# Row maxima sent by SyncE instead of ScalarE, with the score stacks loaded one group further ahead in SyncE's order

## The chip, the cores and the metric

One Trainium2 chip, one of its cores. The time is that of one execution on the device, in microseconds; of several timed runs the median is given. Beside them stands one execution recorded by the hardware profiler, from which all rows below come.

## The reference

Two transformer-like layers on x of 8 batches x 512 tokens x 128 features. Only the first half of the first layer, the attention, is touched by the change:

```python
h = _layernorm(x) * (1 + ca) + sa
q = split_heads(h @ Wq.T + bq)              # 16 heads of 8
k = split_heads(h @ Wk.T + bk)
v = split_heads(h @ Wv.T + bv)
q_lr = einsum('bhtd,hdr->bhtr', q, Wq_lsr)   # rank 32
k_lr = einsum('bhtd,hdr->bhtr', k, Wk_lsr)
scores = einsum('bhir,bhjr->bhij', q_lr, k_lr) / sqrt(32)
scores = where(causal_mask, -inf, scores)
y = softmax(scores) @ v
x = x + ga * (y @ Wo.T + bo)
```

Behind it come a mixture of experts, then a layer with a recurrent mixing and small per-channel networks. They are the same in both kernels.

## The kernel before

The kernel is written engine by engine: each engine (SyncE, GpSimd, TensorE, ScalarE, VectorE) has its own instruction list, and semaphores order them. Four stages follow each other: setup, attention, experts, mixing. The change lies in the attention stage, some 40 to 460 us.

**Tiling.** A batch has 16 heads, taken 4 at a time: 8 batches x 4 = 32 groups (GROUPS, line 452). Each engine runs `group(q)` for q = 0 to 33 (line 487). LAG = 2 (line 451): while the first pass over the scores (unit 1) runs for group q, the second pass (unit 2) runs for group q - 2. With g1 = q % 4 other work is spread over the groups: layer norm and the transposes of the next batch at g1 = 0, its q and k projections at g1 = 1, output at g1 = 2, its v projection at g1 = 3.

**Score stacks.** q and k are each split into three bfloat16 parts by GpSimd (`split`, line 644), stored to DRAM by SyncE (`store_parts`, line 561), and loaded back as stacks of 72 rows, Qs and Ks, in five slots (`load_qk`, line 576). One group's load is six transfers of 96 KB (line 574). Before issuing, it waits until unit 2 of the group five earlier is done (slot free), until the batch's parts are stored, and until all earlier loads have landed.

**Two passes.** Unit 1 (TensorE line 740, six units) makes the scores, and VectorE takes each row's maximum (line 1067). The negated maxima are split in three as well (`split_maxima`, line 1086), turned by TensorE (`turn_maxima`, line 813), copied by ScalarE into nmT (`copy_maxima`, line 946), and sent by a transfer into rows 72 to 74 of the slot of Qs (`move_maxima`, line 951). Unit 2 (line 759, ten units u = 0 to 9) makes the transposed scores with the maxima subtracted by these rows; ScalarE takes the exponential (line 999); `pv` (line 787) multiplies with v. Unit 2 of group t needs `nm_moved` of group t, that is the transfer made during group t + 1, at the start of group t + 2.

**Order of the work around the change.** TensorE follows a string, `ORDER = "22P122S122S122S122S11"` (line 460): 1 and 2 are units, P is `pv`, S a slot for other work. Unit 2 number u waits for exponential u - 2, since there are two banks. ScalarE's `group(q)` (line 987) runs exponential u and then what hangs on u: `copy_maxima` after u = 3, `move_maxima` after u = 4, the normalisation of line 973 (`norm_f(0)`) also after u = 4 in certain groups of g1 = 3, `copy_y` after u = 1. SyncE's `group(q)` (line 585) runs ahead of the other engines as far as its waits allow: the next x (line 529), the store of the parts, the load of group q + 1, the gates' rows (lines 534 and 538), the normed rows (line 547), a clearing of DRAM (line 552).

Of the kernel before, what the change touches and what calls it, by code (L numbers as in the profile page):

```python
# [32 lines left out]
NPART = 3  # L33
STACK = NPART * NPART * DH
MAX_ROW = STACK
# [13 lines left out]
SLOTS = 5  # L49
# [12 lines left out]
def wait(eng, sem, value):  # L62

    if not (isinstance(value, int) and value <= 0):
        eng.wait_ge(sem, value)
# [304 lines left out]
def attention(nc, a, sb, sem, ps, x_tok, rows, log, ident, identb, neghalf, mod, col, WqP, WkP, WvT, WoT, bcols,  # L370
# [25 lines left out]
    nmT = [sb(f"nmT{p}", [NPART * HG, T], BF16) for p in range(2)]  # L396
# [31 lines left out]
    qk_loaded, nm_moved = sem("qk_loaded"), sem("nm_moved")  # L428
# [7 lines left out]
    nm_chain, nm_filled, nm_copied = sem("nm_chain"), sem("nm_filled"), sem("nm_copied")  # L436
# [15 lines left out]
    GROUPS = NG * B  # L452
# [19 lines left out]
    def x_bank(t, u):  # L472

        if t >= GROUPS - LAG:
            return WIDE[(N2 * (t - (GROUPS - LAG)) + u) % len(WIDE)]
        return X2[u % 2]
# [10 lines left out]
    def groups(group):  # L487

        for q in range(GROUPS + LAG):
            group(q)  # L490

    def projected(q):

        return q // NG + 1 if q // NG + 1 < B else None

    def yn_batch(q):

        return (q - 7) // NG if q >= 7 and (q - 7) % NG == 0 else None
# [5 lines left out]
    def due(q, later):  # L504

        return next((b for b in range(B) if ends_at(b) + later == q), None)
# [18 lines left out]
    with nc.Block() as block:  # L525

        @block.sync
        def _(sp):
            def load_x(b):

                sp.wait_ge(x_loaded, 16 * b)
                sp.dma_start(x_tok[:, b], a["L0_attn_x"][b].rearrange("(n p) f -> p n f", p=P)).then_inc(x_loaded, 16)

            def store_gates():
                sp.wait_ge(bc_copied, 1)
                sp.dma_start(bc_dram.rearrange("b k d -> (b k) d"), rowsb[:]).then_inc(bc_stored, 16)

            def load_gates(b):

                if b >= RING_BC:  # L540
                    sp.wait_ge(u_chain, 2 * (b - RING_BC + 1))
                sp.wait_ge(bc_stored, 16)
                wait(sp, bc_loaded, 16 * b)
                src = bc_dram[b:b + 1, 0:NEAR, :].rearrange("o k d -> o (k d)").to_broadcast([P, NEAR * D])
                sp.dma_start(bc[:, b % RING_BC].rearrange("p k d -> p (k d)"), src).then_inc(bc_loaded, 16)

            def store_normed(b):
                sp.wait_ge(nt_ready, b + 1)
                wait(sp, nt_stored, 16 * b)
                sp.dma_start(nT_dram[b], nT[b % 2][:]).then_inc(nt_stored, 16)  # L550

            def clear(z):
                sp.wait_ge(zero_ready, 1)
                sp.dma_start(sorted_in[z * ZT * P:(z + 1) * ZT * P, :].rearrange("(p n) f -> p n f", p=P),
                             zeros[:]).then_inc(zeroed, 16)

            def store_part(k, par):

                sp.dma_start(parts_out[par][k].rearrange("s r t -> r s t"), part[:, k, :, :]).then_inc(parts_stored, 16)

            def store_parts(b):
                sp.wait_ge(split_chain, 2 * SPLITS * (b + 1))
                wait(sp, qk_loaded, LOADS * NG * (b - 1))
                for k in range(2):
                    store_part(k, b % 2)

            def load_slots(k, t):

                b, g = divmod(t, NG)
                flat = parts_out[b % 2][k].rearrange("s (d h) t -> d s (h t)", h=H)[:, :, g * HG * T:(g + 1) * HG * T]  # L570
                for i in range(NPART):
                    slot_rows = slice(NPART * DH * i, NPART * DH * (i + 1))
                    src = flat if k else flat[:, i:i + 1, :].to_broadcast([DH, NPART, HG * T])
                    sp.dma_start((Qs, Ks)[k][slot_rows, t % SLOTS].rearrange("r h t -> r (h t)"), src).then_inc(qk_loaded, 16)

            def load_qk(t):

                if t >= SLOTS:
                    sp.wait_ge(s2_filled, N2 * (t - SLOTS + 1))
                sp.wait_ge(parts_stored, 32 * (t // NG + 1))  # L580
                sp.wait_ge(qk_loaded, LOADS * t)
                for k in range(2):
                    load_slots(k, t)

            def group(q):
                nb, g1 = projected(q), q % NG
                if g1 == 2 and nb and nb + 1 < B:
                    load_x(nb + 1)
                if g1 == 3 and nb:
                    store_parts(nb)  # L590
                if q + 1 < GROUPS:
                    load_qk(q + 1)
                if q == 1:
                    store_gates()
                if q in (2, 3, 4):
                    load_gates(q - 2)
                if due(q, 4) is not None and due(q, 4) + RING_BC < B:
                    load_gates(due(q, 4) + RING_BC)
                if due(q, 5) is not None:
                    store_normed(due(q, 5))  # L600
                if 0 <= q - NG < TILES // ZT:
                    clear(q - NG)


            for k in range(2):
                sp.wait_ge(split_chain, SPLITS * (k + 1))
                store_part(k, 0)
                sp.wait_ge(parts_stored, 16 * (k + 1))
                load_slots(k, 0)
            groups(group)  # L610
            for b in range(B - 3, B):
                store_normed(b)
            sp.wait_ge(nt_stored, 16 * B)
            sp.wait_ge(zeroed, 16 * (TILES // ZT))
# [315 lines left out]
        def _(act):  # L930
# [15 lines left out]
            def copy_maxima(t):  # L946
                act.wait_ge(nm_filled, t + 1)
                wait(act, nm_moved, 16 * (t - 1))
                act.activation(nmT[t % 2][:], C.bitcast(BF16)[0:NPART * HG, 0:T], ACT.Copy).then_inc(nm_copied, 1)

            def move_maxima(t):
                act.wait_ge(nm_copied, t + 1)
                wait(act, nm_moved, 16 * t)
                act.dma_start(Qs[MAX_ROW:MAX_ROW + NPART, t % SLOTS], nmT[t % 2][:]).then_inc(nm_moved, 16)

            def copy_y(t):
                act.wait_ge(pv_done, t + 1)
                wait(act, yt_filled, t - 1)
                act.activation(yT[t % 2][:], Y, ACT.Copy).then_inc(y_copied, 1)  # L959
# [27 lines left out]
            def group(q):  # L987
                nb, g1, t = projected(q), q % NG, q - LAG
                for u in range(N2):
                    if t >= 0:  # L990
                        act.wait_ge(s2_filled, N2 * t + u + 1)
                        bank, todo = x_bank(t, u), UNITS2[u]
                        h, jb, _ = todo[0]
                        if jb == 2:
                            dst = PR[t % 2][:, h:h + 2, SEG[2][0]:1280]
                            src = bank.rearrange("p (k n) -> p k n", k=2)
                        else:
                            dst, src = PR[t % 2][:, h, SEG[jb][0]:SEG[jb][0] + 512], bank
                        act.activation(dst, src, ACT.Exp).then_inc(exp_done, 1)  # L999
                    if u == 1 and t - 1 >= 0:  # L1000
                        copy_y(t - 1)
                    if u == 3 and 0 <= q - 1 < GROUPS:
                        copy_maxima(q - 1)
                    if u == 4 and 0 <= q - 1 < GROUPS:
                        move_maxima(q - 1)
                    if u == 2 and due(q, 3) is not None and due(q, 3) < LATE - 1:
                        norm_f(1, due(q, 3))
                    if u == 4 and due(q, 1) is not None and due(q, 1) < LATE:
                        norm_f(0, due(q, 1))
                    if u == 6 and logits_batch(q) is not None:  # L1010
                        keep_logits(logits_batch(q))
                    if u == 5 and nb and g1 == 1:
                        copy_full(nb, 0)
                    if u == 9 and nb and g1 == 0:
                        copy_h(nb)
                    if u == 9 and nb and g1 == 1:
                        copy_full(nb, 1)
                    if u == 9 and yn_batch(q) is not None:
                        copy_yn(yn_batch(q))
                    if u == 9 and due(q, 4) is not None:  # L1020
                        copy_normed(due(q, 4))
# [996 lines left out]
```

## Time and profile before

| | |
|---|---|
| timed runs | 795.51 us median of 3 (795.49 to 796.07) |
| profiled execution | 796.66 us, of which the span from first to last instruction is 794.3 |
| TensorE busy over the span | 81%, mean granted clock 0.916 |
| VectorE, ScalarE, GpSimd busy | 68%, 53%, 39% |
| full groups of the attention stage | some 10.3 to 11 us each |

The shares of the whole span mix stages with different limits; the attention stage is to be read by itself, by stretches and by waits. In a timeline row the first two numbers are start and duration in us, then the engine (with q: its sequencer, issuing a transfer), the line, the operation, output and inputs, and how many instructions the row merges. Brackets hold the idle time before the row and what ended it; "issue" means that nothing recorded did.

### The profile page before, as it was taken

The page shows a single profiled execution, that of the slowest core. Times are in us where ns is not written, and L with a number is a line of the kernel's source. Part 1 is how long each engine was busy: PE and PEld are TensorE (multiplying, and loading weights), DVE is VectorE, ACT ScalarE, POOL GpSimd, SP SyncE. Part 2 cuts the span into 40 slices and gives each one's busy share as a digit, 9 for nine tenths or more (in the row PEclk, how much of TensorE's full clock was granted, in tenths as well). Part 3 has the DMA queues.
Part 4 walks back from the last instruction along what each step waited for, and adds up shares of the span by engine and source line. Part 5 has one row for each costly group of instructions (what it writes and reads, how often), then busy time and mean ns, then how long its engine had stood idle before and what let it go on. Part 6 is the DMA issues. An engine that isn't in the chain of part 4 may idle for free. (4 is left out here: it accounts for less than half of the span.)

```text
span 794.3 us, 13566 instructions
## 1 busy us (share of the span) xinstructions
PE 640.4 (81%) x4392; PEld 408.6 (51%) x4392; DVE 543.8 (68%) x1569; ACT 421.7 (53%) x801; POOL 307.5 (39%) x433
## 2 busy tenths in 40 slices
PE   2538999999999999889898537989990678999867
PEld 2323555555565556555455424656660235767656
DVE  2427677888787868877565556766661499999940
ACT  0103576666767666677556201247760227787744
POOL 6323021143526235252313445766006555662120
PEclk9998799999999989999789758999995678999988
DMA  5034323223231432223100018423321000010000
GB/s 123 0 99 126 121 76 113 91 81 117 76 128 57 135 98 91 79 71 105 48 16 2 14 62 280 145 56 82 82 68 33 24 17 14 26 28 28 14 14 26
DMA packets 50755, 56.91 MB, mean 72 GB/s; under 512 B 7920, under 2 KB 41152, under 8 KB 50688
## 3 DMA queue, kind: packets, MB, share of 16 engines
q1 hardware_dynamic: 45664, 51.20, 21.1%
q0 software_dynamic: 2496, 4.42, 1.9%
q10 hardware_dynamic: 2528, 0.44, 0.3%
q8 instruction: 36, 0.59, 0.3%
q14 instruction: 31, 0.25, 0.1%
HBM read 37.65 MB, written 18.01 MB: 70 GB/s over the span
## 5 line engine op out<-in xcount | busy, mean ns | idle before, releaser
L999 ACT ACTIVATE PR<-ps 128x512 f32<-128x512 f32 x320 | 178.2, 595 | 61.7 <-PE ps L783 26.7
L1080 DVE CUSTOM_DVE_ANT_0 masked<-ps,mask_row 128x384 bf16<-128x384 f32 (+1 forms) x256 | 146.0, 618 | 27.8 <-PE ps L752 27.6
L773 PE MATMUL ps<-Qs,Ks 75*128 75x512 bf16 (+3 forms) x512 | 117.5, 312 | 16.0 <-ACT PR L999 15.6
L752 PE MATMUL ps<-Ks,Qs 72*128 72x384 bf16 (+3 forms) x512 | 109.3, 319 | 14.0 <-DMA Ks<-qk_parts 11.8
L1084 DVE TENSOR_REDUCE nmax<-ps 128x4 f32<-128x512 f32 x64 | 60.9, 952 | 47.6 <-PE ps L755 47.6
L796 PE MATMUL ps<-PR,Vg 128*32 128x512 f32 (+3 forms) x1024 | 81.2, 460 | 1.9 <-issue 1.9
L1777 PEld LDWEIGHTS ps<-Wcg,relu 128*128 128x128 f32 x512 | 65.2, 204 | 16.4 <-issue 9.3
L1777 PE MATMUL ps<-Wcg,relu 128*128 128x128 f32 x512 | 67.2, 289 | 7.3 <-ACT relu L1854 4.8
L773 PEld LDWEIGHTS ps<-Qs,Ks 75*128 75x128 bf16 x512 | 48.8, 101 | 45.4 <-ACT PR L999 22.2
L752 PEld LDWEIGHTS ps<-Ks,Qs 72*128 72x128 bf16 x512 | 44.5, 103 | 46.1 <-issue 26.6
L796 PEld LDWEIGHTS ps<-PR,Vg 128*32 128x32 f32 x1024 | 31.4, 114 | 49.0 <-issue 43.7
L1699 POOL DMA_INDIRECT back<-sorted_out,pos_i x32 | 34.7, 1084 | 56.4 <-POOLq L1291 48.0
L959 ACT ACTIVATE yT<-ps 128x512 f32<-128x512 f32 x32 | 19.1, 597 | 57.4 <-PE ps L796 57.4
L1749 PE MATMUL ps<-ident,xnt 128*128 128x128 f32 x64 | 12.6, 330 | 42.5 <-ACT xnt L1822 42.5
L1854 ACT ACTIVATE relu<-s_mlp,b1p,w1p 128x512 f32<-128x512 f32 x64 | 46.5, 802 | 0.3
L682 POOL TENSOR_SCALAR rstd_f<-mv_f 128x4 f32<-128x4 f32 x16 | 4.0, 247 | 107.0 <-DVE mv_f L1128 106.9
L1410 PE MATMUL ps<-gu_w,tn 128*128 x80 | 41.1, 596 | 0.0
L1717 POOL TENSOR_SCALAR rstd_t<-mv_t 128x4 f32<-128x4 f32 x16 | 7.0, 436 | 80.2 <-DVE mv_t L1897 80.2
L1356 POOL DMA_INDIRECT sorted_in<-rows,pos_i x32 | 31.6, 986 | 15.4 <-issue 9.4
L783 PE MATMUL ps<-maskT,identb 128*128 128x256 bf16 x128 | 36.4, 284 | 0.0
L1749 PEld LDWEIGHTS ps<-ident,xnt 128*128 128x128 f32 x64 | 8.3, 164 | 46.7 <-ACT xnt L1822 25.8
L621 POOL TENSOR_SCALAR rstd_a<-mv_a 128x4 f32<-128x4 f32 x8 | 1.9, 232 | 77.7 <-DVE mv_a L1051 77.7
(270 smaller groups left out, 1410.9 us busy)
## 6 DMA issues: line engine op xcount, KB each, us to landing
Qs<-qk_parts SPq DMA_DIRECT2D x96, 96.0 KB
Ks<-qk_parts SPq DMA_DIRECT2D x96, 96.0 KB
qk_parts<-part SPq DMA_DIRECT2D x16, 384.0 KB, 3.1
sorted_in<-zeros SPq DMA_DIRECT2D x20, 132.0 KB, 3.1
tin<-sorted_in SPq DMA_DIRECT2D x40, 66.0 KB, 2.0
bc<-bc_rows SPq DMA_DIRECT2D x8, 320.0 KB, 3.2
sorted_out<-tout SPq DMA_DIRECT2D x20, 128.0 KB, 1.8
x_tok<-in_L_attn_x_dram SPq DMA_DIRECT2D x8, 256.0 KB, 3.6
```

The costliest lines, as they stand in the source:

```text
L752: last = pe.matmul(banks[:, k, j, :], Qs[0:STACK, t % SLOTS, h, ib * P:(ib + 1) * P], Ks[0:STACK, t % SLOTS, h, 0:n], start=(j == 0), stop ...
L773: pe.matmul(bank[:, at:at + T - jb * P], Ks[0:MAX_ROW + NPART, t % SLOTS, hh, jb * P:(jb + 1) * P], Qs[0:MAX_ROW + NPART, t % SLOTS, hh, j ...
L783: last = pe.matmul(bank.rearrange("p (k n) -> p k n", k=4)[:, 0:4:3, :], identb[:], maskT[:], start=False, stop=True, skip_group_check=True)
L796: last = pe.matmul(Y[32 * hh:32 * hh + 32, jb * P:T], Vg[odd][:, jb, hh, :], PR[odd][:, hh, at:at + n], start=(jb == 0), stop=(jb == NB - ...
L999: act.activation(dst, src, ACT.Exp).then_inc(exp_done, 1)
L1080: last = dve.tensor_tensor_reduce(masked[:, ib - 2, h, 0:n], banks[:, k, 0, :], mask_row[:, T - n:T], -1.0, -NEG, ALU.add, ALU.min, nmax[t ...
L1084: dve.tensor_reduce(dst, banks, AX_X, ALU.max, negate=True).then_inc(max_taken, 1)
L1356: pool.indirect_dma_start(sorted_in, bass.IndirectOffsetOnAxis(pos_i[:, n:n + 1], 0), rows[:, n, :], None).then_inc(scattered, 16)
L1410: pe.matmul(TGU[t % AHEAD], tn[t % AHEAD][:], w, start=True, stop=True).then_inc(t_gu, 1)
L1699: pool.indirect_dma_start(back[b % BACKS][:, n, :], None, sorted_out, bass.IndirectOffsetOnAxis(pos_i[:, NB * b + n:NB * b + n + 1], 0)).t ...
L1777: last = pe.matmul(O2[b % 2][:, cols(n)], r[p][:, cols(n)], Wcg[:, b, p, :], start=(p == 0 and n == 0), stop=(p == HP - 1), skip_group_che ...
L1854: act.activation(r[p][:], units[:], ACT.Relu, bias=b1p[:, p:p + 1], scale=w1p[:, p:p + 1]).then_inc(relu_ready, 1)
```

## The change

SyncE gets a function `move_nm`, and ScalarE loses `move_maxima`. In SyncE's group q the maxima of group q - 1 are sent once ScalarE has copied them. Behind that, and not at g1 = 2, the stacks of group q + 2 are loaded, where before group q loaded those of q + 1. At g1 = 3 the first load of the next batch (q + 1) stays right behind the store of its parts, ahead of the maxima, and a second one (q + 2) follows behind the maxima. The stacks of group 1 are loaded ahead of the loop. The number of transfers and their sizes stay.

```diff
+            def move_nm(t):
+                sp.wait_ge(nm_copied, t + 1)
+                wait(sp, nm_moved, 16 * t)
+                sp.dma_start(Qs[MAX_ROW:MAX_ROW + NPART, t % SLOTS], nmT[t % 2][:]).then_inc(nm_moved, 16)
+
             def group(q):
                 nb, g1 = projected(q), q % NG
                 if g1 == 2 and nb and nb + 1 < B:
                     load_x(nb + 1)
                 if g1 == 3 and nb:
                     store_parts(nb)
-                if q + 1 < GROUPS:
                     load_qk(q + 1)
+                if 0 <= q - 1 < GROUPS:
+                    move_nm(q - 1)
+                if g1 != 2 and q + 2 < GROUPS:
+                    load_qk(q + 2)
                 if q == 1:
                     store_gates()
...
+            load_qk(1)
             groups(group)
...
-            def move_maxima(t):
-                act.wait_ge(nm_copied, t + 1)
-                wait(act, nm_moved, 16 * t)
-                act.dma_start(Qs[MAX_ROW:MAX_ROW + NPART, t % SLOTS], nmT[t % 2][:]).then_inc(nm_moved, 16)
-
...
-                    if u == 4 and 0 <= q - 1 < GROUPS:
-                        move_maxima(q - 1)
```

## Rows read from the trace of the kernel before

**Rows 1.** Stretches: length, each engine's busy us (instructions), granted clock, DMA share, GB/s
```profile
95.00:141.00 46.00, 43.84 (x401) 25.17 (x399) 36.85 (x122) 30.53 (x56) 9.37 (x14) 1.00 0.31 96
...
280.00:288.00 8.00, 7.41 (x38) 4.54 (x37) 7.05 (x28) 4.20 (x9) 2.83 (x6) 0.68 0.38 113
```

**Rows 2.** TensorE's waits, 95 to 385 us: total, times, longest
```profile
PE ps L773 <- ACT PR L999: 12.3, 13, 1.5
```

**Rows 3.** ScalarE's waits over the whole span: total, times, longest
```profile
ACT PR L999 <- issue: 6.0, 24, 0.3
ACT x_norm L973 <- issue: 2.0, 6, 0.6
```

**Rows 4.** Timeline of group 11 (ScalarE, TensorE, VectorE, GpSimd)
```profile
176.20 0.75 ACTq L954 DMA_DIRECT2D Qs<-nmT  x1
177.00 1.65 ACT L973 ACTIVATE x_norm<-x_tok,nmean_f,rstd_f 128x128 f32<-128x128 f32 x4 [0.26 <-issue]
179.18 0.39 PE L773 MATMUL ps<-Qs,Ks 75*128 75x512 bf16 x1 [1.18 <-ACT PR L999]
180.10 0.26 DVE L1104 RECIPROCAL rec<-ps 128x16 f32<-128x16 f32 x1 [1.09 <-PE ps L810]
175.56 0.20 POOL L687 TENSOR_TENSOR nmean_f<-nmean_f,rstd_f 128x4 f32<-128x4 f32 x1
```

**Rows 5.** Timeline of group 23 (ScalarE, TensorE) and group 31 (ScalarE)
```profile
318.12 1.65 ACT L973 ACTIVATE x_norm<-x_tok,nmean_f,rstd_f 128x128 f32<-128x128 f32 x4 [0.59 <-issue]
320.31 0.39 PE L773 MATMUL ps<-Qs,Ks 75*128 75x512 bf16 x1 [1.52 <-ACT PR L999]
...
416.63 1.65 ACT L973 ACTIVATE x_norm<-x_tok,nmean_f,rstd_f 128x128 f32<-128x128 f32 x4 [0.29 <-issue]
```

**Rows 6.** Timeline of group 6 (ScalarE, TensorE)
```profile
123.37 0.71 ACTq L954 DMA_DIRECT2D Qs<-nmT  x1
124.13 1.73 ACT L999 ACTIVATE PR<-ps 128x512 f32<-128x512 f32 x3 [0.23 <-issue]
124.78 0.39 PE L773 MATMUL ps<-Qs,Ks 75*128 75x512 bf16 x1 [0.32 <-ACT PR L999]
```

**Rows 7.** Timeline of group 8 (TensorE)
```profile
147.78 0.63 PE L810 MATMUL ps<-ident,xn 128*128 128x128 f32 x4 [0.89 <-DVE yn L1108]
```

**Rows 8.** Timeline of SyncE's queue, and of TensorE's group 8
```profile
122.37 0.91 SPq L559 DMA_DIRECT2D qk_parts<-part  x2
128.22 2.04 SPq L574 DMA_DIRECT2D Ks<-qk_parts  x3
130.31 0.44 SPq L554 DMA_DIRECT2D sorted_in<-zeros  x1
132.93 2.06 SPq L574 DMA_DIRECT2D Qs<-qk_parts  x3
...
138.07 0.38 PE L773 MATMUL ps<-Qs,Ks 75*128 75x512 bf16 x1
141.06 0.40 PE L752 MATMUL ps<-Ks,Qs 72*128 72x128 bf16 x4
```

**Rows 9.** Timeline of ScalarE's queue, groups 7 and 8: the maxima's transfers
```profile
133.28 0.72 ACTq L954 DMA_DIRECT2D Qs<-nmT  x1
...
143.60 0.71 ACTq L954 DMA_DIRECT2D Qs<-nmT  x1
```

**Rows 10.** DMA issues: KB each, median us from issue to landing
```profile
bc_rows<-rowsb SPq DMA_DIRECT2D x1, 32.0 KB, 3.8
```

**Rows 11.** Timeline of ScalarE: line 959 in groups 16, 17, 20 and 21
```profile
231.21 0.60 ACT L959 ACTIVATE yT<-ps 128x512 f32<-128x512 f32 x1 [1.57 <-PE ps L796]
242.26 0.60 ACT L959 ACTIVATE yT<-ps 128x512 f32<-128x512 f32 x1 [1.57 <-PE ps L796]
...
277.12 0.60 ACT L959 ACTIVATE yT<-ps 128x512 f32<-128x512 f32 x1 [1.57 <-PE ps L796]
291.34 0.60 ACT L959 ACTIVATE yT<-ps 128x512 f32<-128x512 f32 x1 [2.50 <-PE ps L796]
```

## The prediction

> **What bounds the kernel now.** I read the table by stretches first. From 95 to 141 us, four full groups of the attention stage, TensorE is busy 43.84 of 46 us at a granted clock of 1.00 (2.4 GHz); VectorE comes next with 36.85 [rows 1]. So a group, some 10.3 to 11 us, is mostly TensorE's own work, and a microsecond saved elsewhere counts only where TensorE stands idle for it. Hence the list of waits next, once for TensorE and once for ScalarE. From 95 to 385 us TensorE's longest item is 12.3 us in 13 waits for the exponentials of line 999 [rows 2]. ScalarE has 24 short gaps (6.0 us) before an exponential and 6 (2.0 us) before the normalisation of line 973 that nothing in the trace releases [rows 3]. The timeline shows what these gaps are: the maxima's transfer, ACTq line 954, occupies ScalarE's sequencer for 0.71 to 0.75 us; it runs beside one exponential, and the next instruction starts 0.05 us after its end [rows 4, 6]. Exponentials with no transfer between them stand in one merged row of 1.73 us for three, without a gap [rows 6]. So the transfer costs ScalarE 0.23 to 0.29 us a group, always after the fifth exponential (u = 4).
>
> **What is removed.** ScalarE loses 32 waits and 32 issues. I take the four kinds of group one by one and ask whether TensorE waits behind the gap.
>
> Groups 11, 15, 19, 23, 27, 31 (q % 4 = 3): after the transfer ScalarE runs four normalisations (1.65 us), then the exponential that frees the bank of unit u = 7. In group 11 TensorE stands 1.18 us for it, and VectorE then waits 1.09 us for TensorE, so nothing shields the rest of the group [rows 4]. The statistics that line 973 needs were ready at 175.76 (POOL line 687, 175.56 + 0.20), and it began at 177.00: the transfer alone held it. All six groups have this wait of TensorE, from 1.18 (group 11) to 1.52 us (group 23), each longer than the gap before it [rows 4, 5]. Gain: five gaps of 0.26 (group 11) to 0.29 (group 31); of group 23's 0.59 I count 0.3, since nothing makes its transfer longer than the others [rows 4, 5]. 0.26 + 4 x 0.29 + 0.3 = 1.7 us.
>
> Group 6: a gap of 0.23, and TensorE waits 0.32 right behind it [rows 6]. Gain 0.2 us. This is the one group of q % 4 = 2 that is so; later ones put the output projection into that place.
>
> Groups 4, 8, 12 (q % 4 = 0): the same gap and wait, but later in the group TensorE waits 0.89 us for VectorE's line 1108 [rows 7], which stands in VectorE's list behind the next batch's layer norm. That chain does not start at ScalarE; gain 0, and 3 x 0.23 = 0.7 at most.
>
> Other groups: most have the gap (24 + 6 in all [rows 3]), but a projection, the logits or the output stands in TensorE's list at that place and covers it. Gain 0; the cover gone, it would be 0.23 each. The end of all bounds is every gap, 6.0 + 2.0 = 8.0 us [rows 3], which the covered places exclude.
>
> **What SyncE takes on.** One issue a group of about 0.72 us, the price on ScalarE's queue. It has the room: twice 2.04 us for a group's six loads and 0.44 for a clearing [rows 8], of 143.60 - 133.28 = 10.3 from one group's maxima to the next [rows 9]. What matters is what stands behind the new wait: in its order the loads two groups ahead, the gates' rows, the normed rows, the clearing, the next x, and every fourth group the store of the projected parts with the first load of the next batch.
>
> The common loads: before, a load starts when the last has landed or a slot is free. After, it starts behind the maxima in the middle of the group. Group 10's would go at 143.60 + 0.72 = 144.3 [rows 9], takes 4.2 to issue (two rows of 2.04 and their distance) and 2.7 to land (128.22 + 2.04 to 132.93 [rows 8]), so 151.2; its first score would be that of group 8 at 141.06 [rows 8] and two such groups, 161.7: ten microseconds later. Cost 0.
>
> The batch's first load is the tight one. In group 6 the maxima could be issued at 123.37 [rows 6]; with 0.71 and a clearing of 0.44 SyncE comes to the store at 124.6, where it stood at 122.37 before: 2.2 us late. The load lands at 135.2 instead of 132.93, and the first score of group 8 starts at 141.06 [rows 8]. Six microseconds are left; cost 0. SyncE is free again at 130.3 + 2.2 = 132.5, before the next maxima can go at 133.28 [rows 9], so these are not late either. For the other batches the same sum gives a slip of about 1 us or less.
>
> The maxima themselves: issued at 133.28 as before, needed at 138.07 by the first unit 2 of group 8 [rows 8, 9]. The trace has no landing for this transfer. Nearest row: 3.8 us for a 32 KB store to DRAM, the longer way [rows 10]; the other end is a load's landing, 132.93 - 130.26 = 2.7 after its issue [rows 8]. Even the longer gives 137.1. Cost 0, with 1.0 us left.
>
> The Trainium skill, "DMA: Bandwidth & Descriptors", section "Queues, rings and completion order", says that each DMA engine takes a queue's descriptors in ring order and goes round between queues packet by packet. By that the maxima lose a ring of their own and would stand behind the six loads where these are still in flight. What this would give is the last rival below; no run so far shows it.
>
> **Sum.** 1.7 + 0.2 = 1.9 us, bounds 1.5 (gaps pass at 0.23) and 2.6 (groups 4, 8, 12 too). The profiled execution took 796.66 us, span 794.3; it lies 1.15 us above the median of the timed runs, 795.51. So 796.66 - 1.9 = 794.8 profiled, and 793.6 as a median. A measurement of this kernel tells 0.2%, or 1.6 us, from no change: faster means below 793.9, slower above 797.1.
>
> **The rivals.**
> *The gain is taken back (795.4).* TensorE is dense, and each saved piece could turn into a wait for VectorE's maxima later in the group; group 8 has such a wait, 0.89 us [rows 7]. Against it: in group 11 VectorE was waiting for TensorE, not the other way round [rows 4]. That the issue is not what made the gap comes out here too: 795.5.
> *The granted clock falls elsewhere.* In group 20 it fell to half (mean 0.68 in 280 to 288 us, against 1.00 in the groups of 95 to 141), and the group took 291.34 - 277.12 = 14.2 us against 242.26 - 231.21 = 11.05 for its like [rows 1, 11]. One such stretch is worth 3.2 us. TensorE does the same kinds of work in both, so little decides it, and the change shifts all later groups by 0.2 to 1.9 us. One fewer: 790.4. One more: 796.8. One more with no gain, or two more: 798.7 to 800.
> *Maxima stuck behind the stacks, slower (799).* The place: the groups before a new batch, where SyncE issues the batch's first six loads ahead of the maxima on one queue. If the maxima could move only when these have landed (135.2) and took 3.8 us, they would land at 139.0, 0.9 late for 138.07; in the six batches after the first, 6 x 0.9 = 5.4 us: 793.6 + 5.4 = 799. It decides once a maxima transfer takes over 4.8 us from issue. Against it: a small transfer in an emptying queue, and loads whose issue ended before it. The Trainium skill's rule on rings, cited above, is the reason to count this case at all; this trace neither bears it out nor speaks against it.
>
> **How the numbers follow.** Forecast 793.6, chance 0.42, its own range 792.9 to 794.6; of the 0.42, 0.29 lies below 793.9. Taken back, 0.14. A half-clock stretch fewer (or more gaps passing), 0.17. One more, 0.13; more than that, 0.08. Maxima stuck, 0.06. Faster: 0.29 + 0.17 = 0.46. Same: 0.13 + 0.14 + 0.13 = 0.40. Slower: 0.14. The range goes from 789.9, below one half-clock stretch fewer, to 798.0, above one more; out stay the last two and a tail of the third, under 0.2.
>
> **What would show it.** Right: no gap before line 973 and before the exponential after the copied maxima; TensorE's wait in groups 11 to 31 shorter by 0.26 to 0.29 (some 0.9 us left); no wait of line 773 for a transfer; first-of-batch loads at most 2.2 us later and no more of TensorE's idle time put down to them. Wrong: a gap of 0.2 us that stays on ScalarE; groups as long as before though it is gone; a wait of unit 2 for Qs<-nmT; another number of groups at half clock, which would be a change of 3 us that no step of mine brings.

## The result, and the profile after

The changed kernel took 785.19 us (median; 783.63 to 796.52 in four executions), the kernel before 795.79 beside it (795.49 to 797.85 in four): ratio 0.9855, 95% interval 0.9825 to 0.9884. That is 10.6 us, where 1.9 was forecast. One thing must be known to read it: executions of one kernel differ (by 18 us for the kernel before and by 13 for the changed one, in the experiments) with the time for which TensorE's clock was granted at half, and four are too few to average that. The ratios, here and in the table, leave out executions more than 1.5% above the fastest of their kernel (here the one of 796.52 us); every other figure takes all of them. The experiments below measure the scatter and take it out; what the change itself is worth comes out as 4.3 us.

The page of the changed kernel: span, the granted clock in 40 equal slices (tenths), and two groups of instructions (count, busy us, mean ns, idle us before and its main cause).

```profile
span 782.4 us, 13566 instructions
PEclk9999799999999999899999659999995678999999
L1003 ACT ACTIVATE PR<-ps 128x512 f32<-128x512 f32 x320 | 175.1, 594 | 55.6 <-PE ps L792 28.1
L782 PE MATMUL ps<-Qs,Ks 75*128 75x512 bf16 (+3 forms) x512 | 115.4, 307 | 11.3 <-ACT PR L1003 10.9
```

The profiled execution took 784.19 us at a mean granted clock of 0.926 (before: 796.66 at 0.916). Lines have moved by 4 on ScalarE (exponential 999 to 1003, normalisation 973 to 977) and by 9 on TensorE (unit 2, 773 to 782). TensorE's waits in the attention stage, 95 to 385 us (total, times, longest), which answer [rows 2]:

```profile
PE ps L782 <- ACT PR L1003: 10.0, 11, 1.2
PE ps L819 <- DVE yn L1110: 3.7, 3, 1.2
```

The wait for exponentials has gone from 12.3 to 10.0 us and its longest from 1.5 to 1.2, though the same window now holds half a group more. The second row is the wait of groups such as 8, for which 0 was forecast: 0.89 us there before [rows 7], 1.23 now, so what these groups save on ScalarE they give back here. ScalarE's list of waits has no "issue" entry left in this stretch; the 24 + 6 gaps of [rows 3] are gone. Group 11, against [rows 4]:

```profile
174.24 0.60 ACT L1003 ACTIVATE PR<-ps 128x512 f32<-128x512 f32 x1
174.73 1.64 ACT L977 ACTIVATE x_norm<-x_tok,nmean_f,rstd_f 128x128 f32<-128x128 f32 x4
176.90 0.39 PE L782 MATMUL ps<-Qs,Ks 75*128 75x512 bf16 x1 [0.80 <-ACT PR L1003]
177.84 0.26 DVE L1106 RECIPROCAL rec<-ps 128x16 f32<-128x16 f32 x1 [0.71 <-PE ps L819]
```

TensorE's wait fell from 1.18 to 0.80: 0.38, not the 0.26 of the gap. The first two rows say why. The normalisation starts at 174.73, while the exponential runs until 174.84: neighbouring activations overlap by 0.11 us. Before, it started 0.26 after the exponential's end. The transfer had taken away the gap and the overlap, 0.37 together, and a list of idle times shows only the first. Group 23, against [rows 5]:

```profile
310.68 0.60 ACT L1003 ACTIVATE PR<-ps 128x512 f32<-128x512 f32 x1 [0.20 <-PE ps L789]
311.17 1.64 ACT L977 ACTIVATE x_norm<-x_tok,nmean_f,rstd_f 128x128 f32<-128x128 f32 x4
313.34 0.39 PE L782 MATMUL ps<-Qs,Ks 75*128 75x512 bf16 x1 [0.82 <-ACT PR L1003]
```

Here the wait fell from 1.52 to 0.82. That is the 0.59 gap and the 0.11 of overlap: all of the gap went with the transfer.

SyncE's queue in groups 6 to 8, and TensorE's group 8, against [rows 8]:

```profile
121.80 0.77 SPq L588 DMA_DIRECT2D Qs<-nmT  x1
123.13 0.96 SPq L559 DMA_DIRECT2D qk_parts<-part  x2
126.89 2.10 SPq L574 DMA_DIRECT2D Qs<-qk_parts  x3
131.37 0.77 SPq L588 DMA_DIRECT2D Qs<-nmT  x1
133.63 2.08 SPq L574 DMA_DIRECT2D Qs<-qk_parts  x3
...
136.21 0.38 PE L782 MATMUL ps<-Qs,Ks 75*128 75x512 bf16 x1
139.20 0.40 PE L761 MATMUL ps<-Ks,Qs 72*128 72x128 bf16 x4
```

The store now stands behind the maxima, 0.76 us later by the clock of the span in a group that begins 1.5 us earlier, so 2.3 late against the forecast's 2.2. The batch's first load has landed by 133.6 (the next load of line 574, which waits for that, goes then), 5.6 us before its first score at 139.20. Maxima issued at 131.37 are used at 136.21, 4.8 us later, and neither TensorE row has a wait.

The lines of copied y (ScalarE, line 963) mark the starts of groups 20, 21, 24 and 25, against [rows 11]; behind them TensorE's stretch of group 24 (columns as in [rows 1]):

```profile
274.01 0.60 ACT L963 ACTIVATE yT<-ps 128x512 f32<-128x512 f32 x1 [1.57 <-PE ps L805]
285.07 0.60 ACT L963 ACTIVATE yT<-ps 128x512 f32<-128x512 f32 x1 [1.57 <-PE ps L805]
...
319.49 0.60 ACT L963 ACTIVATE yT<-ps 128x512 f32<-128x512 f32 x1 [1.57 <-PE ps L805]
333.72 0.60 ACT L963 ACTIVATE yT<-ps 128x512 f32<-128x512 f32 x1 [2.45 <-PE ps L805]
320.00:330.00 10.00, 9.41 (x58) 6.37 (x57) 8.95 (x37) 5.87 (x12) 2.94 (x7) 0.76 0.24 79
```

Group 20 is at full clock now, 11.06 us instead of 14.22; group 24 has fallen to half in its place, 14.23 instead of 11.04. Of the 11.9 us between the two profiled spans, some 3 to 4 are differences that repeat in other executions; the rest is the balance of such exchanges: group 3 starts 1.5 us earlier, group 20 gives 3.2, 24 takes 3.2, 28 gives 2.9, 29 gives 5.3 (of which 0.74 repeats), 31 takes 1.3.

### The profile page after: what moved, and what is told of

It is laid out like the page before. It is cut to its first block and busy times, and to the rows that moved or that the text cites. A ratio compares the mean times of both kernels' runs of the same rounds, so it can differ in the third digit from the quotient of the medians.

```text
span 782.4 us, 13566 instructions
## 1 busy us (share of the span) xinstructions
PE 633.7 (81%) x4392; PEld 406.0 (52%) x4392; DVE 543.2 (69%) x1569; ACT 418.5 (53%) x801; POOL 308.1 (39%) x433
## 5 line engine op out<-in xcount | busy, mean ns | idle before, releaser
L1003 ACT ACTIVATE PR<-ps 128x512 f32<-128x512 f32 x320 | 175.1, 594 | 55.6 <-PE ps L792 28.1
L782 PE MATMUL ps<-Qs,Ks 75*128 75x512 bf16 (+3 forms) x512 | 115.4, 307 | 11.3 <-ACT PR L1003 10.9
L805 PE MATMUL ps<-PR,Vg 128*32 128x512 f32 (+3 forms) x1024 | 78.5, 448 | 1.9 <-issue 1.9
L1583 DVE SCALAR_TENSOR_TENSOR tsil<-tth,ps 128x256 f32<-128x256 f32 x40 | 16.9, 421 | 22.4 <-ACT tth L1486 22.4
```

What stands on the lines that cost most here:

```text
L782: pe.matmul(bank[:, at:at + T - jb * P], Ks[0:MAX_ROW + NPART, t % SLOTS, hh, jb * P:(jb + 1) * P], Qs[0:MAX_ROW + NPART, t % SLOTS, hh, j ...
L805: last = pe.matmul(Y[32 * hh:32 * hh + 32, jb * P:T], Vg[odd][:, jb, hh, :], PR[odd][:, hh, at:at + n], start=(jb == 0), stop=(jb == NB - ...
```

## The experiments

**Theory:** the transfer's issue on ScalarE is the whole direct cost, a few us; the rest of the 10 us is the clock's scatter, which the change doesn't alter. **Rivals:** the order of SyncE's loads gives the gain; or the change makes the clock better on average; or it is the time at which the transfer happens, not ScalarE's lost time.

All kernels ran on one chip, in two sets with executions of the kernel before in each. With c the mean granted clock of an execution, h = 2 (1 - c) x span is its time at half clock. Over the 33 executions of the kernel before in the first set, each us of h goes with 0.47 us of span (0.45 over the 22 in the second). So "span - h/2" compares kernels at equal clock, as far as that slope holds for them; it is left out where h is far from that of before. Errors are standard errors.

| kernel | median us (range; executions) | ratio to before, 95% | mean h | span - h/2 |
|---|---|---|---|---|
| before, set 1 | 792.83 (785.66 to 803.94; 33) | | 125.6 | 729.16 ± 0.20 |
| e0_after_again | 789.35 (784.07 to 796.83; 12) | 0.9967 [0.9923, 1.0011] | 126.1 | 724.85 ± 0.33 |
| e1_order_only | 794.73 (786.69 to 800.66; 12) | 1.0032 [0.9991, 1.0073] | 127.9 | 729.38 ± 0.33 |
| e2_pause | 791.58 (787.26 to 796.41; 12) | 1.0000 [0.9960, 1.0039] | 121.6 | 728.87 ± 0.20 |
| e3_before_fill | 784.06 (782.45 to 785.50; 10) | 0.9901 [0.9867, 0.9934] | 107.6 | |
| before, set 2 | 795.86 (786.40 to 801.98; 22) | | 129.3 | 728.73 ± 0.22 |
| e4_after_fill | 779.34 (776.87 to 781.94; 6) | 0.9803 [0.9757, 0.9848] | 104.8 | |
| e5_loads_near | 790.58 (786.03 to 796.19; 12) | 0.9961 [0.9916, 1.0007] | 117.8 | 729.79 ± 0.55 |
| e6_after_fill_more | 773.47 (771.76 to 775.13; 6) | 0.9732 [0.9688, 0.9775] | 82.8 | |
| e7_before_later | 797.30 (787.41 to 807.54; 12) | 0.9976 [0.9929, 1.0023] | 133.7 | 728.34 ± 0.69 |

**e0_after_again: the changed kernel once more.** No edit.

> The changed kernel itself, timed again beside the kernel before, to see how both scatter. Theory G (the transfer's gap on ScalarE is worth some 3 us, the rest of the 11 is where the granted clock falls, which differs from one execution to the next): times between 784 and 797 us, and they follow the clock: by the first two spans, 782.4 us at 0.926 and 794.8 us at 0.912, half a microsecond of span for each microsecond at half clock; at equal clock the changed kernel lies 3 us below the kernel before. Theory D (with less idle time TensorE keeps its full clock): nearly all executions at 784 to 786, those of before all at 795 to 798. Theory L (the loads' new places give the gain): the same as D, but with no difference of the clock at equal span.

The kernel before gives 785.66 to 803.94, the changed one 784.07 to 796.83, with the same mean time at half clock, 125.6 and 126.1 us. So no effect of the change on the clock is seen (0.6 ± 3.5 us of h). The mean differs by -4.1 us (95%: -7.5 to -0.7), at equal clock by -4.3 ± 0.4. The first comparison's 10 us had the four executions of the kernel before bunched in the upper half of its scatter, and three of the four of the changed kernel at the low end of its own.

Group lengths, from one copied y to the next, where they differ at full clock (before, then changed): 5: 10.82, 10.76; 6: 9.90, 9.58; 9: 10.82, 10.77; 11: 11.54, 11.16; 15: 11.76, 11.35; 17: 12.34, 12.30; 19: 11.77, 11.35; 23: 12.06, 11.36; 27: 11.76, 11.36. Those are 2.8 us. Group 29, at half clock in the trace of before, takes 11.71 in e1 and e3 and 10.97 here (0.74), group 31 12.15 in e3 and 11.93 in e4 (0.2). Together 3.7, within two standard errors of 4.3. Groups 4, 8 and 12 have 11.04 to 11.06 in both. Group 26 is not counted: 11.21 in the trace of before and 10.75 here, but 10.75 in e1 and e3 too, which keep the transfer on ScalarE.

**e1_order_only: SyncE's loads as changed, the transfer back on ScalarE.**

```diff
 # against the changed kernel; SyncE keeps its wait for the copied maxima
             def move_nm(t):
                 sp.wait_ge(nm_copied, t + 1)
-                wait(sp, nm_moved, 16 * t)
-                sp.dma_start(Qs[...], nmT[t % 2][:]).then_inc(nm_moved, 16)
...
 # ScalarE: move_maxima as in the kernel before
+                    if u == 4 and 0 <= q - 1 < GROUPS:
+                        move_maxima(q - 1)
```

> Only half of the change: ScalarE still sends the maxima, and SyncE waits for the copied maxima and loads two groups ahead as in the changed kernel. Theory L: 784 to 787 us. Theories G and D: the 30 gaps of 8.0 us on ScalarE are there again, TensorE waits 1.2 us in group 11, and the time is that of before, 795.5, with the clock's scatter of 3 us to both sides.

All of the gain is gone (0.2 ± 0.4 us above the kernel before at equal clock). Its waits of ScalarE have the gaps back, and so has group 11:

```profile
ACT PR L1006 <- issue: 5.0, 20, 0.3
...
175.32 0.75 ACTq L961 DMA_DIRECT2D Qs<-nmT  x1
176.12 1.65 ACT L980 ACTIVATE x_norm<-x_tok,nmean_f,rstd_f 128x128 f32<-128x128 f32 x4 [0.26 <-issue]
178.30 0.39 PE L780 MATMUL ps<-Qs,Ks 75*128 75x512 bf16 x1 [1.18 <-ACT PR L1006]
```

Group 29 shows what the forecast left out. First e1, then the changed kernel (e0):

```profile
387.04 0.22 PE L784 MATMUL ps<-maskT,identb 128*128 128x128 bf16 x1
387.25 0.72 ACTq L961 DMA_DIRECT2D Qs<-nmT  x1
387.76 0.39 PE L780 MATMUL ps<-Qs,Ks 75*128 75x384 bf16 x2 [0.17 <-ACT PR L1006]
388.32 1.73 ACT L1006 ACTIVATE PR<-ps 128x512 f32<-128x512 f32 x3 [0.62 <-PE ps L790]
388.97 0.39 PE L780 MATMUL ps<-Qs,Ks 75*128 75x512 bf16 x1 [0.71 <-ACT PR L1006]
```

```profile
381.85 0.57 ACT L958 ACTIVATE nmT<-ps 12x512 bf16<-12x512 bf16 x1
382.33 2.25 ACT L1003 ACTIVATE PR<-ps 128x512 f32<-128x512 f32 x4
```

Without the transfer, four exponentials follow each other in one row. With it the exponential after u = 4 starts at 388.32, 0.35 after the transfer's end, and the trace puts the 0.62 us before it down to TensorE's line 790, not to the issue. Yet that line belongs to unit 6, and this is exponential 5, whose bank the product of line 784 had filled by 387.26. The list of "issue" gaps, from which the forecast started, doesn't hold this place. In the other groups from 80 us on the next activation starts 0.05 to 0.11 us after the transfer's end; here and in group 23 it is 0.35 to 0.4, in the traces of before, e1 and e3 alike. What takes the other 0.3 isn't shown.

**e2_pause: the changed kernel with a copy of 256 columns on ScalarE where the transfer was issued.**

```diff
+                    if u == 4 and 0 <= q - 1 < GROUPS:
+                        act.activation(pause[:], mask_row[:, 0:256], ACT.Copy)
...
+            act.wait_ge(mask_done, 12)     # ahead of ScalarE's first copy, copy_h(0)
```

> The changed kernel, but where ScalarE issued the transfer it now copies 256 columns of a constant into a tile that nobody reads, some 0.35 us: the gap is back without the transfer. Theory G: groups 11, 15, 19, 23, 27, 31 as long as before (11.5 us from line 959 of group 11 to that of group 12, against 11.15), 3 us more than the changed kernel at equal clock, and a clock that scatters. Theory D: all of the gain gone, 795 to 797 us in nearly all executions. Theory L: 784 to 786, the loads are as in the changed kernel.

```profile
34.38 0.78 ACT L946 ACTIVATE hT<-ps,mod 128x512 f32<-128x512 f32 x1 [17.95 <-POOL maskT L652]
...
177.13 0.60 ACT L1004 ACTIVATE PR<-ps 128x512 f32<-128x512 f32 x1
177.62 0.41 ACT L1010 ACTIVATE pause<-mask_row 128x256 bf16<-128x256 bf16 x1
177.93 1.64 ACT L978 ACTIVATE x_norm<-x_tok,nmean_f,rstd_f 128x128 f32<-128x128 f32 x4
180.10 0.39 PE L783 MATMUL ps<-Qs,Ks 75*128 75x512 bf16 x1 [1.11 <-ACT PR L1004]
```

The copy delays the normalisation by 0.31 us (177.93 against 177.62), TensorE's wait is 1.11 again. Groups 6, 11, 15, 19, 23, 27 and 29 are each 0.30 to 0.32 us longer than in the changed kernel, 2.2 us with crumbs. So ScalarE's lost time alone costs TensorE as much, in each of these places. It isn't the whole of the transfer's cost: in groups 23 and 29 the transfer cost 0.70 and 0.74, and the other 0.4 of each the copy doesn't bring back. At equal clock the kernel is 4.0 ± 0.4 us above the changed one and within 0.3 of the one before, but not all of that is the copy: the edit's wait for the mask (first row) starts ScalarE's first copy at 34.38 us, against 32.8 to 33.4 in the other traces, and the first copied y comes at 89.90, against 88.59 in e0 with as much time at half clock before it. Without these 1.3 us some 2.7 are left, near the 2.2 of the groups.

**e3_before_fill: the kernel before, with TensorE's idle time filled.** Eight more products with the identity are added to the mask's in one unit 2 each of groups 11, 15 to 31, of 13, 17 to 29 and of 16, 20, 24, 28: 15 places. They go into the same bank of scores and add the mask again: what is masked is masked more.

```diff
+                for _ in range(extra):     # 8 in the places named, else 0
+                    pe.matmul(bank[...], identb[:], maskT[...], start=False, stop=False, ...)
```

> The kernel before, with some of TensorE's idle time filled: the mask's product is added 8 more times (it only makes masked scores more negative) into units u = 6 of groups 11, 15, ... 31, u = 4 of groups 13, 17, ... 29 and u = 7 of groups 16, 20, 24, 28, each time ahead of a wait of TensorE for ScalarE that is as long. Theory D: the half-clock stretches at 283, 378 and 392 us go, 785 to 790 us, mean clock 0.925 or more, with the gaps on ScalarE unchanged. Theory G: the clock changes as it may, 792 to 799, the waits that are filled are no shorter in sum. Theory L: 795.5.

More work, less time: the mean is 9.8 us lower (95%: 8.0 to 11.6), h falls from 125.6 to 107.6, and the standard deviation from 4.7 to 1.1 us. ScalarE's gaps are those of before (first row). The windows are of before and then of e3, for 230 to 370 and 370 to 435 us:

```profile
ACT PR L1016 <- issue: 5.0, 20, 0.3
```

```profile
230.00:370.00 140.00, 129.14 (x1130) 78.74 (x1123) 109.97 (x373) 96.78 (x184) 58.02 (x84) 0.98 0.29 93
370.00:435.00 65.00, 59.60 (x471) 34.25 (x472) 39.67 (x144) 38.60 (x74) 13.93 (x23) 0.84 0.09 29
```

```profile
230.00:370.00 140.00, 136.18 (x1240) 85.60 (x1233) 111.82 (x381) 99.36 (x190) 58.04 (x84) 1.00 0.30 95
370.00:435.00 65.00, 54.90 (x517) 34.18 (x515) 44.58 (x155) 41.27 (x81) 23.59 (x39) 1.00 0.09 30
```

In the second stretch the clock goes from 0.84 to 1.00 and TensorE does more products (517 for 471, since e3 is further on by then) in less busy time. So filling the idle places held the clock. The Trainium skill, "TensorE: Matmul & The Clock Gate", section "Part 1: The HAM clock gate", says that the low clock is the default and that activity lifts it; these rows agree. The same section calls the penalty of the ramp under 1% of a typical span. One stretch at half clock costs some 3.2 us here, 0.4%, which agrees; but an execution can have several, and one kernel's executions lie 18.3 us apart, 2.3%.

**e4_after_fill: the changed kernel with the same fill.** The edit of e3.

> The changed kernel with the same filling of TensorE's idle time as in the run before (mask products added 8 more times in 16 groups). Theory 'two independent terms': the transfer off ScalarE saves 4.3 us (the difference of span less half the time at half clock, 729.2 before and 724.9 after) and the filling another 9.8 through the clock (784.0 against 793.8 for the kernel before with and without it): 784.0 - 4.2 = 779.8 us. Rival 'the same idle time': the fillings stand in the very waits that the change shortens (0.8 us are left of 1.18 in group 11, the filling takes 0.9), so they push TensorE back, and 782 to 784 comes out.

779.34 us against e3's 784.06. The means differ by 4.3 ± 0.9 us, of which some 1.1 to 1.4 goes with less time at half clock (104.8 for 107.6); the two stand in different sets. The cleanest comparison of all is between their traces, where the clock is 1.00 from the first copied y to the last (first e3, then e4):

```profile
87.84 0.60 ACT L976 ACTIVATE yT<-ps 128x512 f32<-128x512 f32 x1 [3.36 <-PE ps L813]
429.14 0.60 ACT L976 ACTIVATE yT<-ps 128x512 f32<-128x512 f32 x1 [2.52 <-PE ps L813]
```

```profile
88.47 0.60 ACT L980 ACTIVATE yT<-ps 128x512 f32<-128x512 f32 x1 [3.61 <-PE ps L822]
425.98 0.60 ACT L980 ACTIVATE yT<-ps 128x512 f32<-128x512 f32 x1 [2.52 <-PE ps L822]
```

That is 341.30 against 337.51, 3.8 us less, in the same groups as without the fill (0.34 in group 6, 0.37 to 0.41 in 11, 15, 19 and 27, 0.69 in 23, 0.73 in 29, 0.22 in 31). So the change keeps its gain beside the fill, and the transfer's cost there isn't made of clock.

**e6_after_fill_more: the fill in two more places.** Ten products in group 2, ahead of the half-clock stretch at the start, and 48 products into a bank that is no longer needed at the end of the attention stage, before the last rows are turned.

```diff
+                if q == 2 and u == 3:
+                    extra = 10
 # TensorE, end of attention
+            for _ in range(48):
+                pe.matmul(Y[:, 0:2 * P], identb[:], maskT[...], start=True, stop=True)
```

> The same, and two more places filled: unit u = 3 of group 2 (10 more mask products, ahead of the wait of 1.6 us for the split maxima after which the clock falls at 75 us), and 48 products into a bank that is free ahead of TensorE's wait of 5.7 us for line 1108 at the end of the attention stage. If idle TensorE is what lets the clock fall: the stretch of 10 to 14 us at half clock near 75 us goes (group 3 starts some 4 us sooner) and the stretch at the end starts later: 774 to 777 us. If the clock fell there for another reason: as the run without these two.

773.47 us, 2.7% under the kernel before (95%: 2.25 to 3.1), and the fastest of all here; h falls to 82.8 us. The stretch from 72 to 90 us, of before and then of e6:

```profile
72.00:90.00 18.00, 16.20 (x96) 8.12 (x95) 10.51 (x31) 7.80 (x14) 4.82 (x8) 0.62 0.39 127
```

```profile
72.00:90.00 18.00, 16.84 (x148) 10.53 (x146) 15.06 (x46) 11.97 (x22) 4.97 (x8) 1.00 0.39 121
```

The clock holds at 1.00 instead of 0.62, and group 3 starts at 83.80 instead of 88.81 (88.47 in e4). How much the 48 products at the end give by themselves wasn't tried.

**e5_loads_near: the changed kernel with its loads one group ahead, as before, behind the maxima.**

```diff
-                if g1 != 2 and q + 2 < GROUPS:
-                    load_qk(q + 2)
+                if q >= 1 and q + 1 < GROUPS:
+                    load_qk(q + 1)
```

> The changed kernel, but the stacks are loaded only one group ahead, behind the maxima: what the second part of the change avoids. A group's load then starts some 0.7 us after its maxima's copy (in the middle of the group before), needs 4.2 us to issue and 2.7 to land. By the rows of group 8, copy at 143.5 and first score of group 9 some 8.7 us later, it lands 7.7 us after the copy: theory 'slack' gives 1 us to spare and 725 us of span less half-clock time, as the changed kernel. Rival 'late loads': SyncE's clearing and stores stand ahead of it too, and TensorE waits 0.5 to 3 us a group for Ks in most groups: 10 to 60 us slower.

At equal clock most or all of the gain is gone: 4.9 us more than the changed kernel (729.79 against 724.85; 4.2 with the slope of these two kernels' own executions, 0.42), 1.1 ± 0.6 more than the kernel before of its own set. The times themselves don't show it: the mean, 790.56, is near that of e0, 789.69, since these executions have less time at half clock, 117.8 us against 129.3 of the kernel before in the same set. That is 3.5 standard errors, so the edit may have brought it; no run here shows whether it did. TensorE's wait for loads (95 to 385 us) and the first score of group 7:

```profile
PE ps L760 <- DMA Ks<-qk_parts: 2.7, 5, 1.1
130.39 0.40 PE L760 MATMUL ps<-Ks,Qs 72*128 72x128 bf16 x4 [0.66 <-DMA Ks<-qk_parts]
```

The groups give a part that doesn't hang on the clock. Group 7 takes 11.05 instead of 10.32, 8 11.30 instead of 11.04, 14 10.95 instead of 10.75, 23 11.50 instead of 11.36, 27 12.30 instead of 11.36: 2.3 us; where the rest lies isn't shown. The expectation, that a load one group ahead still had about 1 us to spare, was wrong for some groups and right for most. The new order of loads brings nothing by itself (e1), but without it a load behind the maxima, which starts only in the middle of the group, comes too late in some.

**e7_before_later: the kernel before, its transfer two exponentials later.**

```diff
-                    if u == 4 and 0 <= q - 1 < GROUPS:
+                    if u == 6 and 0 <= q - 1 < GROUPS:
                         move_maxima(q - 1)
```

> The kernel before, ScalarE still sends the maxima, but after exponential u = 6 instead of u = 4. The loads are as before. Theory G (what costs is the place of the gap: TensorE stands idle right behind u = 5): most of the 4.3 us come back although ScalarE still issues 32 transfers, span less half of the half-clock time 725 to 727. Rival 'every issue costs its gap': 729. Rival 'late maxima': sent 1.5 to 2 us later they land after the first unit 2 of the next group wants them, a wait of line 773 for Qs<-nmT and more than 729.

```profile
176.91 1.64 ACT L973 ACTIVATE x_norm<-x_tok,nmean_f,rstd_f 128x128 f32<-128x128 f32 x4
178.37 0.75 ACTq L954 DMA_DIRECT2D Qs<-nmT  x1
178.44 1.71 ACT L999 ACTIVATE PR<-ps 128x512 f32<-128x512 f32 x3
...
188.82 0.71 ACTq L954 DMA_DIRECT2D Qs<-nmT  x1
189.58 1.80 ACT L999 ACTIVATE PR<-ps 128x512 f32<-128x512 f32 x3 [0.23 <-issue]
```

Groups 11, 15, 19, 23, 27 and 29 are as short as in the changed kernel (11.15, 11.35 and 10.98): there the transfer now hides beside exponentials. Group 10 is 0.18 shorter than in either kernel. But groups 3, 5, 7, 9, 13, 16, 17, 21, 24 and 25, which hid it before, are longer by 0.13 to 0.35 each (group 3: 10.64 for 10.29; group 16: 11.26 for 11.05), 2.0 us in all, and 28, 30 and 32 by 0.16 to 0.33. The expectation was most of the gain back; at equal clock 0.4 ± 0.7 us came. The groups say the same, with 3.2 us gained and 2.8 lost: at both places that were tried some groups pay, and the later one mostly exchanges which.

## Why the prediction was right or wrong

**What bounds the kernel; the place of the cost.** Right. The gaps behind the transfer are gone and TensorE's waits behind them are shorter; e1 brings the whole cost back with the transfer on ScalarE, and e2 some 0.3 us in each of these places with ScalarE's lost time alone.

**The five gaps of 0.26 to 0.29.** The mechanism was right, the term too small. Each of groups 11, 15, 19 and 27 gained 0.38 to 0.42 us, not the gap, because the gap starts where the exponential ends and the next activation would have started 0.11 before that. The forecast had a sign of it in [rows 6]: three exponentials of 0.60 us in a row of 1.73. Group 31's gain is about 0.2.

**Group 23.** Mis-sized: 0.3 counted of a 0.59 gap, since nothing made that transfer longer than the others. It gained 0.70. The transfer was no longer, 0.72 us; the next activation started 0.40 us after its end. That the gap fell away whole when the transfer moved (e0, e7) shows that it hung on the transfer at this place; the copy of e2 brings back only 0.30, and why the gap is 0.3 longer there than in its like isn't shown.

**Group 6.** 0.2 forecast, 0.32 measured: the whole of TensorE's wait behind the gap is gone.

**Other groups at nothing.** Right for most: groups 7, 10, 13, 14, 18, 21, 22, 24 and 25 keep their length to 0.03 in e0. Wrong for group 29, 0.74 us: it has no "issue" gap, since the trace puts ScalarE's wait there down to TensorE. The step that failed is the list: only gaps marked "issue" were followed, not every transfer. Groups 4, 8 and 12 at nothing: right, 11.05 in both; in 4 and 8 TensorE's wait for VectorE's line 1108 (now 1110) took the gain back (0.89 to 1.23 in group 8).

**The sum.** 1.9 forecast, bounds 1.5 to 2.6; 4.3 ± 0.4 at equal clock. By groups: 0.38 to 0.42 for each of four, 0.70, 0.32, 0.2, 0.74 and 0.15 for crumbs, 3.7. The failed step is here: the direct term was mis-sized, by the overlap of 0.11 us at each place, by 0.4 in group 23 and by the 0.74 of group 29, which stood at nothing. The upper bound of 2.6 was no bound, since it added only places and not the overlap; the lower one, seven gaps of 0.23, is 1.6 and not 1.5; the "end of all bounds", 8.0, held.

**SyncE.** Right in each step. The store ahead of a batch's first load is issued 2.3 us later in group 6 (2.2 forecast) with 5.6 us left (6 forecast), and 0.7 to 1.2 later in groups 10 to 26 (about 1 forecast); the maxima are in time. e5 adds that the order is no free choice.

**Rivals.** *Taken back*: no, the group lengths keep the gain, but for 4, 8 and 12. *Maxima stuck behind the stacks*: no. Maxima issued at 131.37, behind six loads, were used at 136.21 without a wait, within the 4.8 us that the rival named as its point of decision; the Trainium skill's rule on ring order ("DMA: Bandwidth & Descriptors", section "Queues, rings and completion order") cost nothing at this distance, and no run here isolates it. *The granted clock falls elsewhere*: this was the case that moved the first result most, and the forecast priced it as single stretches of 3.2 us, one fewer or one more. The same kernel's executions differ by up to 18 us in it. No run shows that the change had a part in its sign.

**The number and its range.** 785.19 lies below 789.9; so does the repeated median, 789.35, by half a microsecond. Direction right, size not. Two steps failed: the direct gain, which lacked 2.4 us, and the price of the clock. The forecast let the clock move by one stretch of 3.2 us and took the time for known to 1.6 us, from three executions of before that differed by 0.6 (795.49 to 796.07); 33 executions show a standard deviation of 4.7. The clock made the larger part of the first difference, some 6 of 10.6 us, and that it went the forecast's way was luck. What stays open is why the early executions of before lay so close together (the chip of those isn't known to be the same), and what decides in one execution where the clock falls.

## What to carry to other kernels

A DMA issue in an engine's list can cost more than the idle time behind it: add the overlap that neighbouring instructions have without it, and follow every such issue, also where the trace names another releaser. Here the issue cost nothing to be seen in SyncE's list, but what is queued behind its new wait had to be issued a step earlier. Before a fraction of a percent is argued, look at how far executions of one kernel differ in granted clock; if it is more than the gain, compare at equal clock or fill the idle places of TensorE, which here gave more (9.8 us) than the change. And an edit that tests one place can move another: look at where its trace first parts from the others, as with e2's start.

## What the hardware showed beyond expectation

One unchanged kernel on one chip took 785.66 to 803.94 us, with 0.45 to 0.47 us for each us at half clock. Products without use, put where TensorE idled, cut the time at half clock from 125.6 to 107.6 us, the standard deviation from 4.7 to 1.1 us, and the time by 1%. A transfer of 12 KB held the issuing engine's sequencer for 0.71 to 0.78 us in the traces of the two kernels; on ScalarE, beside an exponential of 0.60, that left 0.37 us of delay in group 11. In groups 23 and 29 it left some 0.3 more, in one of them under another name in the list of waits.
